# Attention scores from high and low parts: one four-pass float32 product replaced by three one-pass products on four row groups

**Profiler page.** One profiled execution on the slowest core, in us unless ns is written; L12 is line 12 of the kernel. 1 busy time (PEld: TensorE's weight loads), 2 busy tenths in 40 slices (PEclk: granted clock), 3 DMA queues, 4 the chain that ended last, 5 costly groups with the idle time before them and its releaser, 6 DMA issues.

```text
span 2310.4 us, 44136 instructions
## 1 busy us (share of the span) xinstructions
PE 2157.8 (93%) x16897; PEld 1619.4 (70%) x16897; DVE 1286.2 (56%) x2433; ACT 1484.6 (64%) x3396; POOL 775.0 (34%) x729
## 2 busy tenths in 40 slices
PE   5899999989999999889997999999999979998899
PEld 3676767767676767567776887667676758776787
DVE  4878787888878788743232234445455443233331
ACT  4888888888888888862233345887888873333431
POOL 3412121171615142444354243221313153355430
PEclk9999999999999999899998999999999989999999
DMA  4001020030111111311132223101101211222211
GB/s 160 10 1 56 2 70 15 29 101 34 51 47 47 46 43 56 101 38 63 64 101 87 96 84 110 35 24 40 37 26 51 71 54 56 91 73 91 73 60 51
DMA packets 73719, 135.55 MB, mean 59 GB/s; under 512 B 8252, under 2 KB 8872, under 8 KB 73512
## 3 DMA queue, kind: packets, MB, share of 16 engines
q1 hardware_dynamic: 71784, 129.59, 17.0%
q10 hardware_dynamic: 1728, 3.15, 0.4%
HBM read 103.34 MB, written 29.36 MB: 57 GB/s over the span
## 4 chain that ended last, share of the span: by engine, by line
PE 68%; ACT 14%; POOL 7%; issue 5%; DVE 4%; DMA 2%; SPq 0%; ACTq 0%; POOLq 0%; DVEq 0%
PE psum L731 15%; PE psum L732 14%; PE psum L733 14%; PE psum L834 11%; ACT probs L1193 6%; PE psum L857 6%; PE psum L872 6%; POOL xin L592 3%; ACT xin L1162 3%; ACT pT L1187 2%; PE psum L826 2%; POOL res L614 1%; POOL rstd L590 1%; POOL w_lo L582 1%; DVE hT_lo L1047 1%
## 5 line engine op out<-in xcount | busy, mean ns | idle before, releaser
L1187 ACT ACTIVATE pT<-psum 128x512 f32<-128x512 f32 x768 | 455.4, 596 | 186.3 <-PE psum L834 183.8
L1193 ACT ACTIVATE probs<-probs,rowmin 128x512 f32<-128x512 f32 x768 | 550.4, 721 | 12.1 <-DVE rowmin L1020 10.6
L834 PE MATMUL psum<-ident,probs 128*128 128x128 f32 x3072 | 473.6, 278 | 30.8 <-ACT xin L1162 28.7
L834 PEld LDWEIGHTS psum<-ident,probs 128*128 128x128 f32 x3072 | 362.9, 142 | 148.5 <-issue 86.5
L998 DVE SCALAR_TENSOR_TENSOR probs<-psum,mask 128x2048 f32<-128x2048 f32 x128 | 293.2, 2291 | 161.3 <-PE psum L857 160.9
L1020 DVE CUSTOM_DVE_ANT_0 probs<-probs,maskadd 128x512 f32<-128x512 f32 x512 | 370.4, 767 | 3.3
L1228 ACT ACTIVATE probs<-psum,vecs 128x512 f32<-128x512 f32 x128 | 88.3, 690 | 414.0 <-PE psum L733 413.9
L872 PEld LDWEIGHTS psum<-pT,v_sb 128*32 128x32 f32 x6144 | 159.4, 111 | 158.4 <-issue 82.6
L606 POOL COPY rspread<-rinv 128x512 f32<-128x512 f32 x48 | 40.4, 841 | 634.8 <-DVE rinv L1029 634.8
L1047 DVE TENSOR_TENSOR hT_lo<-probs,hT_hi 128x512 fp32r<-128x512 f32 x128 | 94.5, 739 | 278.1 <-ACT hT_hi L1235 277.7
L592 POOL TENSOR_SCALAR xin<-xin,moments,rstd 128x512 f32<-128x512 f32 x108 | 233.3, 2160 | 11.8
(11 more groups left out here) (78 smaller groups left out, 3738.7 us busy)
## 6 DMA issues: line engine op xcount, KB each, us to landing
resid<-res SPq DMA_DIRECT2D x96, 256.0 KB, 2.0
xin<-resid SPq DMA_DIRECT2D x96, 256.0 KB, 3.1
res<-resid SPq DMA_DIRECT2D x96, 256.0 KB, 4.6
xin<-in_ctx SPq DMA_DIRECT2D x32, 256.0 KB, 4.7
w_raw<-in_L_xattn_w SPq DMA_DIRECT2D x32, 256.0 KB, 3.8
xin<-in_x SPq DMA_DIRECT2D x16, 256.0 KB, 4.3
res<-in_x SPq DMA_DIRECT2D x16, 256.0 KB, 4.5
mask<-in_mask_Bx1xSxS_ff SPq DMA_DIRECT2D x16, 256.0 KB, 2.6
```

Of the source, the lines that this page charges most:

```text
L834: end = nc.tensor.transpose(dst[:, kt * P:(kt + 1) * P], probs[:, n % PROBS, kt * P:(kt + 1) * P], ident[:, :])
L1187: nc.scalar.activation(pT[:, n % G, :, :].rearrange("p k q -> p (k q)"), psum[:, TRANS + e % 2, :], ACT.Copy)\
L1193: nc.scalar.activation(probs[:, n % PROBS, :], probs[:, n % PROBS, :], ACT.Exp, bias=rowmin[:, c:c + 1], scale=-1.0, accum_out=rowsum[:, c ...
```

**Starting point.**

| | before |
|---|---|
| median of 3 runs | 2311.36 us (2309.59 to 2312.26) |
| profiled execution | 2312.19 us, span 2310.4 us |
| mean granted TensorE clock | 0.983 of full speed |
| TensorE products (PE) busy | 2157.8 us (93% of the span) |
| ScalarE (ACT) busy | 1484.6 us (64%) |
| VectorE (DVE) busy | 1286.2 us (56%) |
| GpSimd (POOL) busy | 775.0 us (34%) |

**Task.**

```python
def attention(q, k, v, mask):                        # layer 0, self and cross
    scores = jnp.einsum('bhqd,bhkd->bhqk', q, k) / jnp.sqrt(jnp.float32(HD))
    scores = scores * mask - 10000.0 * (1.0 - mask)
    probs = jax.nn.softmax(scores, axis=-1)
    return jnp.einsum('bhqk,bhkd->bhqd', probs, v)

x = x + attention(split(ln1(x) @ w_qkv + b_qkv)) @ w_ao + b_ao
x = x + attention(ln2(x) @ w_q + b_q, ctx @ w_kv + b_kv) @ w_co + b_co
x = x + gelu(ln3(x) @ w1 + b1) @ w2 + b2
x = x + attention(...)  @ cproj_w + cproj_b          # layer 1: q from ln1(x), k and v from ctx, mask over keys
x = x + gelu(ln2(x) @ fc_w + fc_b) @ proj_w + proj_b
```

**Patch.** The q and k blocks are no longer kept as float32 for all four head groups. ScalarE evicts each block to one shared float32 buffer (`qk32`); GpSimd rounds it to a high part (fp32r) and subtracts to make a low part, in buffers for two head groups. The scores of a slot are then three rounds of four fp32r products (high with high, high with low, low with high), accumulated in the same four PSUM banks. There are 96 blocks to split in a run. Since the buffers hold two head groups, jobs are moved: q2 and k2 go from slots 2 and 3 to slots 4 and 5, the output blocks from slots 4 to 7 to slots 2, 3, 6 and 7, and the last context part of the unit before (its high and low part) about half a slot to a slot earlier. At the start of each chain q1 and k1 are made ahead of the first slot instead of in slots 2 and 3.

```diff
-OUT_AT = 4
+OUT_AT = [2, 3, 6, 7]
@@ jobs_in
+    if u in OPENS:
+        own = {0: [("v", u, 0), ("v", u, 1)], 1: [("v", u, 2), ("v", u, 3)], 4: [("q", u, 2)], 5: [("k", u, 2)]}
+    else:
+        own = {0: [("q", u, 1)], 1: [("k", u, 1)], 2: [("o", u - 1, 0)], 3: [("o", u - 1, 1)], 4: [("q", u, 2)],
+               5: [("k", u, 2)], 6: [("o", u - 1, 2)], 7: [("o", u - 1, 3)]}
+    own |= {8: [("k", u, 3)], 9: [("q", u, 3)]}
...
@@ buffers
-        q32 = sb("q32", [P, NG, S])
-        k32 = sb("k32", [P, NG, S])
+        qk_hi = [sb("q_hi", [P, 2, S], f32r), sb("k_hi", [P, 2, S], f32r)]
+        qk_lo = [sb("q_lo", [P, 2, S], f32r), sb("k_lo", [P, 2, S], f32r)]
...
+        qk32 = sb("qk32", [P, S])
@@ GpSimd
+            def split(key):
+                what, u, j = key
+                which = 0 if what == "q" else 1
+                pool.wait_ge(a_free, a_no[key] + 1)
+                if j >= 2:
+                    pool.wait_ge(s_done, 3 * G * (QUADS * body_of(u) + TT * (j - 1)))
+                elif body_of(u):
+                    pool.wait_ge(s_done, 3 * G * (QUADS * (body_of(u) - 1) + TT * (j + 3)))
+                nc.gpsimd.tensor_copy(qk_hi[which][:, j % 2, :], qk32[:, :]).then_inc(qk_hi_done, 1)
+                pool.wait_ge(qk_hi_done, qk_no[key] + 1)
+                nc.gpsimd.tensor_tensor(qk_lo[which][:, j % 2, :], qk32[:, :], qk_hi[which][:, j % 2, :].bitcast(f32),
+                                        ALU.subtract).then_inc(qk_lo_done, 1)
...
@@ GpSimd, attention_slot: after the tiles of this slot, ahead of spread and tile_high(amid)
+                for key in jobs_in(u, s - 1) if s else [] if u in OPENS else jobs_in(u - 1, QUADS - 1):
+                    if key[0] in "qk":
+                        split(key)
@@ GpSimd, ahead of each chain (first chain: ahead of and behind the low parts of four weight pieces)
+            split(("q", 0, 0))
+            split(("k", 0, 0))
...
+            split(("q", 0, 1))
+            split(("k", 0, 1))
@@ TensorE, scores
-                    pe.wait_ge(a_free, max(a_no["q", u, j], a_no["k", u, j]) + 1)
+                    pe.wait_ge(qk_lo_done, max(qk_no["q", u, j], qk_no["k", u, j]) + 1)
...
-                for g in range(G):
-                    h = slice(HD * g, HD * (g + 1))
-                    mm(bank(SCORE + g), q32[h, j, qt * P:(qt + 1) * P], k32[h, j, :], start=True, stop=True)\
-                        .then_inc(s_done, 1)
+                ts = slice(qt * P, (qt + 1) * P)
+                for i, (q_part, k_part) in enumerate(((qk_hi[0], qk_hi[1]), (qk_hi[0], qk_lo[1]), (qk_lo[0], qk_hi[1]))):
+                    for g in range(G):
+                        h = slice(HD * g, HD * (g + 1))
+                        mm(bank(SCORE + g), q_part[h, j % 2, ts], k_part[h, j % 2, :], start=i == 0, stop=i == 2)\
+                            .then_inc(s_done, 1)
@@ TensorE, ahead of each chain
-                for kt in range(KT):
-                    qk_part(("k", chain[0], 0), kt)
+                for key in (("k", chain[0], 0), ("q", chain[0], 1), ("k", chain[0], 1)):
+                    for kt in range(KT):
+                        qk_part(key, kt)
@@ VectorE, attention_slot: context_low of the last group, from behind the row minimum to ahead of the masking
+                if s == 2 and not opens:
+                    context_low(base - 1)
                 if KINDS[u // B] != "keys":
                     mask_scores(u, s)
...
-                if s == 2 and not opens:
-                    context_low(base - 1)
@@ ScalarE, evict
-                if u not in OPENS:
-                    act.wait_ge(s_done, G * (QUADS * (body - 1) + TT * (i + 1)))
+                if qk_no[key]:
+                    act.wait_ge(qk_lo_done, qk_no[key])
                 name, c = biases[u // B][0 if what == "q" else 1]
-                nc.scalar.activation((q32 if what == "q" else k32)[:, i, :], src, ACT.Identity, bias=vec(name, c + i))\
-                    .then_inc(a_free, 1)
+                nc.scalar.activation(qk32[:, :], src, ACT.Identity, bias=vec(name, c + i)).then_inc(a_free, 1)
@@ ScalarE, attention_slot: context_high of the last group, from the middle of slot 2 to the end of slot 1
-                if s % TT == 2 and s != 6 and not (u in OPENS and s == 2):
+                if s in (10, 14):
                     context_high(base + s // TT - 1)
...
+                if s == 1 and u not in OPENS:
+                    context_high(base - 1)
```

More of the change, by code:

```diff
@@ L58, in jobs_in @@
 def jobs_in(u, s):
[L60 to L72, removed]
+    if u in OPENS:
[4 more added lines that the diff above has]
+    own |= {8: [("k", u, 3)], 9: [("q", u, 3)]}
     n = u + 1
-    return [[("v", n, 0)], [("v", n, 1)], [("v", n, 2)], [("k", n, 0)], [("q", n, 0)], [("v", n, 3)]][s - 10]
+    if u not in ENDS:
+        own |= {10: [("v", n, 0)], 11: [("v", n, 1)], 12: [("v", n, 2)], 13: [("k", n, 0)], 14: [("q", n, 0)],
+                15: [("v", n, 3)]}
+    return own.get(s, [])
 def tiles_in(u, s):
@@ L117, in __init__ @@
     def __init__(self):
-        self.t_no, self.a_no, self.d_no = {}, {}, {}
+        self.t_no, self.a_no, self.d_no, self.qk_no = {}, {}, {}, {}
         self.x_no, self.ln_no = {}, {}
@@ L134, in job @@
             numbers[key] = len(numbers)
+            if key[0] in "qk":
+                self.qk_no[key] = len(self.qk_no)
             self.before[key] = on[bank]
@@ L156, in __init__ @@
             job(("k", chain[0], 0), 1)
+            job(("q", chain[0], 1), 7)
+            job(("k", chain[0], 1), 6)
             for u in chain:
@@ L225, in xattn_program @@
     plan = Plan()
-    t_no, a_no, d_no, x_no, ln_no = plan.t_no, plan.a_no, plan.d_no, plan.x_no, plan.ln_no
+    t_no, a_no, d_no, x_no, ln_no, qk_no = plan.t_no, plan.a_no, plan.d_no, plan.x_no, plan.ln_no, plan.qk_no
     piece_no, low_no, pieces = plan.piece_no, plan.low_no, plan.pieces
@@ L343, in xattn_program @@
         d_free = sem("d_free")
+        qk_hi_done = sem("qk_hi_done")
+        qk_lo_done = sem("qk_lo_done")
         s_done = sem("s_done")
@@ L493, in attention_slot @@
                         load_tile(("l", n + 1, 2 * s - 23))
-                if u not in OPENS and OUT_AT < s <= OUT_AT + TT:
-                    store("o", u - 1, s - OUT_AT - 1)
+                if u not in OPENS and s - 1 in OUT_AT:
+                    store("o", u - 1, OUT_AT.index(s - 1))
                 if s == 10:
@@ L700, in mlp_unit @@
                         weight_low(piece)
+                    split(("q", u + 1, 0))
+                    split(("k", u + 1, 0))
                     keys_part(u + 1)
+                    split(("q", u + 1, 1))
+                    split(("k", u + 1, 1))
                 else:
@@ L848, in scores @@
                 if qt == 0:
-                    pe.wait_ge(a_free, max(a_no["q", u, j], a_no["k", u, j]) + 1)
+                    pe.wait_ge(qk_lo_done, max(qk_no["q", u, j], qk_no["k", u, j]) + 1)
+                if u in OPENS and s == 0:
+                    pe.wait_ge(a_free, a_no["k", u, 0] + 1)
                 if quad:
@@ L991, in mask_scores @@
                 quad = QUADS * body_of(u) + s
-                dve.wait_ge(s_done, G * (quad + 1))
+                dve.wait_ge(s_done, 3 * G * (quad + 1))
                 if not (u in OPENS and s < 2):
@@ L1056, in attention_slot @@
                     tile_low(amid)
-                if not opens and OUT_AT < s <= OUT_AT + TT:
-                    add_residual(("o", u - 1, s - OUT_AT - 1))
+                if not opens and s - 1 in OUT_AT:
+                    add_residual(("o", u - 1, OUT_AT.index(s - 1)))
+                if s == 2 and not opens:
+                    context_low(base - 1)
                 if KINDS[u // B] != "keys":
@@ L1329, in mlp_unit @@
                     evict(("k", n, 0))
+                    evict(("q", n, 1))
+                    evict(("k", n, 1))
                 else:
@@ L1359, in _ @@
             opening_high(11)
+            evict(("q", 0, 1))
+            evict(("k", 0, 1))
             for chain in CHAINS:
```

**Forecast.** The prediction took TensorE to bound the attention slots, so time off the scores should mostly come off the end. It summed -38 + 5 + 7 + 4 = -22 us to 2289 us, range 2264 to 2322.

**Effect.** Change in run time: +0.61%.

The changed kernel took 2325.2 us (median of 4 runs, 2322.58 to 2327.64) against 2311.36 us: 1.0061 of the time before, 95% interval 1.0043 to 1.0078. It is slower by 14 us. The profiled execution took 2326.02 us with a span of 2324.2 us, at a mean granted TensorE clock of 0.981 (0.983 before).

A forecast was written before the change was run, and what follows sets the result against it.

The forecast's parts named there:

- The scores save 0.20 us a slot: Attention slots: three rounds of one-pass products with start-up take 0.87 us instead of 1.07 us, saving 0.20 us a slot.
- the strongest rival: Score products of four row groups do not run side by side: 1.6 us a slot more, near 2600 us; slower overall 0.18.
- 38 us in 192 slots: All attention slots: the 0.20 us saved on the scores of each slot comes off the end, 38 us in 192 slots.
- 5 us for VectorE: GpSimd's 96 splits stretch VectorE's work, but VectorE idles in most slots: 5 us added.
- 7 us for the chain starts: Chain starts: two jobs ahead of the first slot, 5.3 us, and waits on splits, less lighter slots: net 7 us for both.
- 4 us for the context chain: Ten unit boundaries: the earlier output blocks press the end of the context chain, 4 us added.
- The milder rival: Splits stall VectorE in half the slots and bring 2325 us; no chance of its own, slower overall 0.18.

**Why the prediction was wrong.**

The main cause: GpSimd's instructions that read SBUF, the splits and the bias adds that the splits push into the same slots, stretch VectorE's row minima, which have both operands in SBUF. The splits cost 28 us, most of it in this way, and the shorter scores gave back only 12 us. With TensorE's three rounds and the moved jobs but nothing split (all rounds from the high parts), the kernel took 2297.3 us; with the splits, 2325.2 us. With the splits replaced by fills with zeros of about the same length, which write SBUF but read nothing, it took 2302.9 us: 22 of the 28 us went with the reading. Splits that nothing uses, beside float32 scores, raised 2309.5 to 2341.9 us.

Point by point:

- *The scores save 0.20 us a slot.* Right within 0.04 us. The values began 0.91 us behind the scores, not 1.07 us. The twelve fp32r products run four at a time, so the strongest rival, products one after another at 2.64 us a slot, was wrong.
- *38 us in 192 slots.* Wrong, and this is the first step that failed: the saving was multiplied by all slots because the chain of waits lay mostly on TensorE. Three rounds in place of float32 scores, with nothing split, were worth 12 us. In a unit with the key mask 7 of 16 slots became 0.16 to 0.18 us shorter and the others not at all. In those that begin with ScalarE evicting the bank that the next linear job writes, TensorE waited for the eviction instead: 0.16 us idle ahead of the linear product in a slot of 7.03 us both before and after. With that eviction put ahead of two exponentials in ScalarE's order, the same exchange of scores was worth 20 us (2279.2 to 2259.3 us), and 13 of 16 slots gave it.
- *5 us for VectorE, since it idles in most slots.* Wrong, and with the other terms as measured the step that turned the sign: of the 28 us that the splits cost, all but 3.0 us lie behind the first chain's start, so the term was mis-sized by a factor of five. VectorE does idle in most slots, but not in those where a split meets two or three row minima and a bias add. The row minimum's mean rose from 767 to 862 ns, 48.7 us in all; exponentials waited 34.1 us for row minima between 60 and 1040 us, 7.1 us before. The last slot of a self-attention unit went from 6.77 to 8.07 us, slot 11 of the last such unit from 9.86 to 14.70 us. The share of idle time was an average over slots, and the split's cost falls on the few that have none to spare.
- *7 us for the chain starts and 4 us for the context chain.* Wrong in sum, though small: the moved jobs alone took the kernel to 0.9984 of the time before (0.9974 to 0.9994), about 4 us less. At the first chain the later start, 5.5 us, came back in lighter slots (8.4 us); with the splits that chain's start then cost 3.0 us. The earlier output blocks did cost about what was forecast, some 5.6 us in two slots of ten units, if these slots are their price, which no run shows by itself.
- *The milder rival, splits that stall VectorE, 2325 us.* This is what happened, in mechanism. That the time was met too is partly luck: the stalls, of 0.19 us and more, lie in two to six of the 16 slots of eight of the twelve units, not in half of all slots, and the scores saved 12 us, not 38. The rival was named from one row minimum of 1.77 us beside GpSimd's bias adds, and was given too little weight: that row said that a GpSimd instruction that reads can cost a row minimum about 1 us, and 62 of the 96 splits run in slots of units whose row minima read SBUF, so half a microsecond for each of these (an estimate from that row, made after the result) gives 31 us.

The four measured ratios fit together: the saving of the scores and the cost of the splits hardly depend on each other. From moved jobs alone (0.9984), three rounds take off 0.54% without splits (0.9930); from the same with splits (1.0118), 0.57% (1.0061). Splits cost 1.34% with float32 scores and 1.31% with three rounds. So the changed kernel is -0.16 - 0.54 + 1.31 = +0.61% of the time before, which is 14 us.

What says that it is reading that contends, and not time or order on GpSimd: under fills the row minima in a slot of splits took 0.68 to 0.69 us each, under splits 1.07 to 1.77 us, with GpSimd busy for 975.4 us against 989.5 us. And the row minima that read the scores from PSUM kept a mean of 684 ns in every kernel, with some 30 of the splits in their slots. The Trainium skill, in "SBUF — State Buffer", section "Who interferes with whom", states this rule: a VectorE instruction with two SBUF inputs contends with a GpSimd instruction that reads SBUF, not with one that only writes it, and one with at most one SBUF input, outside VectorE's modes that use two ports, does not contend. The trace agrees on all three counts, by the numbers just given. The Trainium skill says in "SBUF — State Buffer", section "SBUF: two separate sides", that whichever of the two starts first has the shared ports for its whole instruction and the other fully blocks. The trace nearly agrees: a row minimum begun during a 1.61 us subtraction took 1.76 us and ended 0.55 us behind the subtraction's end, where one alone takes 0.69 us, so all but about 0.14 us of it (an estimate from these) came behind.

Left open: how much of the cost is the bias adds' new place and how much the splits' own reading was not measured with the adds alone put back. In the run with fills, where the splits no longer read but the adds do, the last slot of a self-attention unit was 0.97 us longer than with nothing split, of 1.48 us in the changed kernel; in a cross-attention unit that slot was 0.25 us shorter, against 1.1 us longer with the splits. So with the splits' reading gone the adds cost little of the whole; what they cost beside splits that read is not shown.

**What to carry to other kernels.**

Before moving work to an idle GpSimd, list the VectorE instructions with two SBUF operands in the slots where it will run, and price each meeting at the rest of the GpSimd instruction; a unit that reads one operand from PSUM is free of it. A saving on the busiest engine counts only in the slots where the next wait behind it isn't already the last to end, so look in one slot at what its next instruction waits for (here one PSUM bank and the eviction's place in ScalarE's order) before multiplying by all slots. An engine that runs ahead of the others hides its work's place; a new wait in its fixed order moves all that stands behind it, here bias adds, into slots that can't bear them.

**What the runs showed of the hardware that was not expected.**

A long stall of TensorE was followed by a lower clock, which lengthened the slot further. In the last self-attention unit, slot 11 took 14.70 us in the changed kernel and 9.86 us before. Two windows of the changed kernel there (us from and to; length; busy us of PE, PEld, DVE, ACT and POOL with their instructions; granted clock, DMA share, GB/s):

```profile
474.00:482.00 8.00, 5.13 (x66) 4.00 (x66) 8.00 (x12) 4.34 (x12) 7.83 (x7) 1.00 0.66 230
482.00:492.00 10.00, 8.29 (x44) 6.11 (x36) 7.52 (x17) 7.40 (x19) 4.45 (x5) 0.66 0.14 54
```

VectorE and GpSimd were busy nearly throughout the first window, TensorE for 5.13 of 8 us; in the second the mean granted clock was 0.66 of full speed, between the two levels of 1.2 and 2.4 GHz, and four transposes that take 0.66 us took 1.11 us. The kernel before, at the same place of the slot and behind it, and the run with fills kept a clock of 1.00:

```profile
470.00:478.00 8.00, 6.35 (x68) 4.52 (x69) 7.46 (x11) 7.15 (x18) 7.02 (x7) 1.00 0.80 277
482.00:492.00 10.00, 8.36 (x77) 5.65 (x77) 9.37 (x19) 8.45 (x22) 8.12 (x9) 1.00 0.09 27
```

```profile
474.00:482.00 8.00, 5.15 (x50) 3.59 (x39) 5.49 (x11) 6.19 (x16) 6.05 (x7) 1.00 0.40 144
480.00:490.00 10.00, 8.81 (x86) 6.24 (x83) 9.45 (x19) 8.62 (x22) 7.44 (x8) 1.00 0.11 29
```

With fills (the second pair) TensorE was busy for hardly more, 5.15 of 8 us, and the clock did not fall; why it fell in the one and not in the other is not shown.

And three rounds of fp32r products on four row groups, with their weights loaded under the round before, took 0.91 us from the first to the next work of the engine against 1.07 us for the float32 product, which is 85%.
